# A recurrence of 512 steps: the loop over packs of 16 steps is replaced by straight-line code

## The chip, the cores and the metric

The kernel runs on one core of a Trainium2 chip. Times are device microseconds from the first to the last instruction of one execution; the median of three runs of the kernel before is 2031.42 us (2030.15 to 2033.73). Five engines work side by side, each with its own list of instructions: PE (TensorE, matmuls), DVE (VectorE), ACT (ScalarE), POOL (GpSimd) and SP, which here only issues DMAs. They meet in semaphores alone.

## The reference

For 32 sequences of 512 tokens the program computes a small language tower. Each token's embedding (128 wide) is masked, sent through one of five experts and put through one attention block with a tanh ahead of the softmax, with the input added back. What comes out is normalised and enters a gated recurrence, and the sum of the residual and a projection of the recurrence's state is the output:

```
def step(h, inp):                       # h: 32 x 256, 512 steps
    xz_t, xr_t, xc_t = inp
    z = sigmoid(xz_t + h @ Wwz.T + bwz)
    r = sigmoid(xr_t + h @ Wwr.T + bwr)
    c = tanh(xc_t + (h * r) @ Ww.T + bw)
    return z * h + (1 - z) * c
out = sigmoid(hs @ Wo.T + bo);  result = h2 + out
```

Each step needs the state that the step before it left, so the 512 steps can't be run side by side; only the input products (x with Wuz, Wur, Wu) and the output product can be done ahead or later.

## The kernel before

**Front part.** 32 sequences pass through a software pipeline (embedding, experts, attention, normalisation); it is written partly as straight-line code and partly as a loop over two sequences (`front_schedule`, L208). It leaves the scan's input in SBUF (`scan_x`) and the residual in DRAM. It is the same before and after.

**Scan.** The state is kept transposed, 256 features as two chunks of 128 partitions, 32 sequences in the free dimension. A step on PE is 64 matmuls of 128x128 weights with a 128x32 moving tile: every operand and weight is split in two fp16 parts, and the state is kept as two summands (u and zh), so that the r gate of the next step can start before the new state is summed. All of PE's scan matmuls show as line L744 (a helper) and are told apart by their operands: u_a, u_b, zh_a, zh_b (r gate), h_a, h_b (z gate), rh_a, rh_b (c gate). Between them stand the side tasks of `side` (L810): input products for the next four steps (operand scan_x, with a bias product) and the output product of the four steps before (operand w_o).

The other engines work in the same order in every step: ACT takes the sigmoid of r in two halves (L446), of z twice (L448, L450) and the tanh of c (L453); DVE and POOL form the products r*h, z*h, (1-z)*c and their fp16 parts (L629 to L657, L381 to L386). Every fourth step ACT (L462), POOL (L397) and SP (L281, L282) also finish an output tile of four steps: sigmoid, sum with the residual, a store and the load of a residual tile for later.

**How the steps are issued.** A body is 8 steps (`BODY`), the two halves of a double buffer in PSUM. `scan_schedule` (L226) is called once by each of the five engines with that engine's own body. It writes a pack of two bodies (16 steps) as straight-line code with constants, and then a loop on that engine, `Fori(1, 32)`, whose body is a pack again: 31 passes of 16 steps, 512 steps in all. Inside the loop, semaphore targets and the addresses of `scan_x`, `out` and the residual depend on the loop register; `rows` (L164) computes them by register arithmetic (`snap`) on each engine. With a plain integer in place of the register the same function returns constants, and the wait carries a constant. The closing of each engine's loop, its counter and its jump back, is recorded under L236.

Of the kernel before, what the change touches and what calls it, by code (L numbers as in the profile page):

```python
# [32 lines left out]
B, S, D, H, E = 32, 512, 128, 256, 5  # L33
# [3 lines left out]
GS = 4  # L37
GC = GS * B
BODY = 2 * GS
PACK = 2  # L40
BIG = float(2 ** 23)
L_CONST = 1e9
EXPERT_SPAN = D // E
# [8 lines left out]
def tower_kernel(nc, x_cols, table, expert_wT, expert_b, attn_w, wxT, bx, bh, whT, woT, bo, consts, out):  # L52
    h2_dram = nc.dram_tensor("residual_scratch", (B, S, D), F32, kind="Internal").ap()

    with ExitStack() as ctx:  # L55
# [108 lines left out]
        def rows(eng, n, per=1, start=0):  # L164


            cache = {}

            def at(k):
                if k not in cache:  # L170
                    value = n * per + (start + k)
                    cache[k] = value if isinstance(n, int) else eng.snap(value)
                return cache[k]
            return at
# [50 lines left out]

        def scan_schedule(eng, body):  # L226

            def pack(n):  # L230
                for i in range(PACK):
                    body(rows(eng, n, BODY * PACK, BODY * i), rows(eng, n, 2 * PACK, 2 * i),
                         rows(eng, n, 16 * PACK, 16 * i), isinstance(n, int) and i == 0)

            pack(0)
            with eng.Fori(1, S // BODY // PACK) as n:  # L236
                pack(n)

        block = ctx.enter_context(nc.Block())

# [2 lines left out]
        def _(sp):  # L243
# [40 lines left out]
            def rows_before(dram, at, q):  # L284
                return dram.rearrange("b s d -> s b d")[bass.ds(at(GS * q - BODY), GS), :, :]

            scan_schedule(sp, results)
            for q in range(2):
                sp.wait_ge(g["o_fin"], S // GS - 1 + q)
# [6 lines left out]
        def _(pool):  # L296
# [93 lines left out]
            def output(count, load, q):  # L390
# [6 lines left out]
                nc.gpsimd.tensor_tensor(fin[:, o], sig[:, o], res[:, o], ALU.add).then_inc(g["o_fin"], 1)  # L397

            scan_schedule(pool, scan)
            output(S // GS, lambda k: 16 * (S // BODY) + k, 0)  # L400


        @block.scalar
        def _(act):
# [52 lines left out]
            def output(count, used, q):  # L457
# [4 lines left out]
                nc.scalar.activation(sig[:, o], pre_o[o], ACT.Sigmoid).then_inc(g["o_sig"], 1)  # L462

            scan_schedule(act, scan)
            output(S // GS, S // GS - 2, 0)

# [448 lines left out]
```

## Time and profile before

| | |
|---|---|
| median of 3 runs | 2031.42 us (2030.15 to 2033.73) |
| profiled execution, span (the page gives no other time of it) | 2031.4 us |
| PE busy | 1856.9 us, 91% |
| DVE busy | 1637.8 us, 81% |
| POOL busy | 870.8 us, 43% |
| ACT busy | 738.8 us, 36% |
| HBM read / written | 18.78 MB / 16.78 MB |
| packets of kind instruction | q8: 356 (5.83 MB); q14: 18 (0.15 MB) |

The front part takes about the first quarter; the scan begins near 520 us and lasts to the end. Busy time is what an engine spent on its instructions; register, branch and semaphore instructions don't count as busy. A matmul's end is modelled and matmuls overlap, so a busy PE isn't a PE at its peak. "Issue" as a releaser means that the engine waited for nothing that the profile shows. Names with a q (PEldq, ACTq) are the sequencers of the engines. PEclk is the clock that PE was granted, as a share of 2.4 GHz; the other level is half of it. A packet of kind instruction brings program code to an engine.

### The profile page before, as it was taken

To read this page: it belongs to the slowest core of one execution; us is meant where nothing else is said; L and a number is where in the kernel's file an instruction comes from. 1 tells how busy PE (TensorE), PEld (TensorE's weight loads), DVE (VectorE), ACT (ScalarE), POOL (GpSimd) and SP (SyncE) were. 2 spreads that over 40 slices of the span, in tenths; PEclk is the share of its full clock that TensorE was granted. 3 is DMA by queue.
4 is the path that set the end of the run, shared out by engine and by line. 5 is a ranking of instruction groups with operands and counts; after the bars stand their busy time and mean duration, and the time that the engine had idled before them with its cause. 6 is when DMAs were issued, how large, how long until landed. Compare 5 with 4: busy or idle time off the path is not lost.

```text
span 2031.4 us, 102253 instructions
## 1 busy us (share of the span) xinstructions
PE 1856.9 (91%) x38986; PEld 1663.6 (82%) x38986; DVE 1637.8 (81%) x9579; ACT 738.8 (36%) x3618; POOL 870.8 (43%) x2278
## 2 busy tenths in 40 slices
PE   4999999998898999999999999899999999999988
PEld 3787888886797888888888888788888888888888
DVE  5877777776797888888888888878888888888887
ACT  1545454545233333333333333333333333333333
POOL 5666666661243333333333333333333333333333
PEclk8999999999999999999999999999999999999999
DMA  2111111110000000000000000000000000000000
GB/s 59 33 40 34 39 34 40 32 41 18 16 17 14 14 14 17 14 14 17 14 14 16 15 14 17 14 14 14 15 16 14 16 15 14 16 15 14 16 15 14
DMA packets 56238, 41.55 MB, mean 20 GB/s; under 512 B 3732, under 2 KB 53426, under 8 KB 55864
## 3 DMA queue, kind: packets, MB, share of 16 engines
q1 hardware_dynamic: 51768, 27.11, 4.6%
q0 software_dynamic: 4096, 8.46, 2.0%
q8 instruction: 356, 5.83, 1.2%
q14 instruction: 18, 0.15, 0.0%
HBM read 18.78 MB, written 16.78 MB: 18 GB/s over the span
## 4 chain that ended last, share of the span: by engine, by line
PE 61%; issue 9%; DVE 6%; ACT 1%; POOL 1%; DMA 0%; POOLq 0%; DVEq 0%
PE bank L744 61%; DVE u_b L651 3%; DVE u L648 2%; DVE u_a L647 2%; ACT c L453 1%; POOL rstd L349 0%; DMA emb<-table,ids_now 0%; POOL emb L311 0%; DVE xf L583 0%; PE bank L669 0%; ACT scan_x L406 0%; POOLq L55 0%; POOLq L179 0%; POOL scales L369 0%; POOL gwork L334 0%
## 5 line engine op out<-in xcount | busy, mean ns | idle before, releaser
L446 ACT ACTIVATE r<-bank 128x32 f32<-128x32 f32 x1024 | 153.0, 198 | 690.3 <-PE bank L744 690.3
L744 PE MATMUL bank<-scan_x,w_x 128*128 (+1 forms) x1548 | 372.9, 324 | 1.1 <-ACT scan_x L406 1.1
L381 POOL TENSOR_TENSOR rh<-r,h 128x32 f32<-128x32 f32 x512 | 134.4, 262 | 536.1 <-ACT r L446 536.1
L383 POOL TENSOR_TENSOR zh<-z,h 128x64 f32<-128x64 f32 x512 | 195.8, 383 | 369.4 <-ACT z L450 369.4
L744 PE MATMUL bank<-u_a,w_h 128*128 128x32 f16 x4096 | 211.4, 179 | 112.0 <-issue 111.7
L629 DVE TENSOR_TENSOR rh_a<-r,h 128x32 f16<-128x32 f32 x1024 | 181.5, 219 | 127.6 <-ACT r L446 120.8
L744 PEld LDWEIGHTS bank<-u_a,w_h 128*128 128x128 f16 x4096 | 167.2, 97 | 117.5 <-issue 114.6
L744 PEld LDWEIGHTS bank<-scan_x,w_x 128*128 128x128 f32 x1548 | 239.3, 195 | 1.8 <-ACT scan_x L406 1.5
L648 DVE TENSOR_TENSOR u<-c,omz 128x32 f32<-128x32 f32 x1024 | 240.0, 234 | 0.1
L744 PE MATMUL bank<-u_b,w_h 128*128 128x32 f16 x4096 | 207.9, 179 | 10.9
L448 ACT ACTIVATE one_less_z<-bank 128x64 f32<-128x64 f32 x512 | 115.0, 225 | 278.5 <-PE bank L744 278.5
L647 DVE TENSOR_TENSOR u_a<-c,omz 128x32 f16<-128x32 f32 x1024 | 199.2, 195 | 13.1 <-ACT c L453 0.2
L744 PEld LDWEIGHTS bank<-zh_a,w_h 128*128 128x128 f16 x4096 | 147.8, 97 | 75.4 <-DVE zh_a L641 72.6
L744 PE MATMUL bank<-rh_a,w_h 128*128 128x32 f16 x4096 | 203.8, 178 | 0.1
L639 DVE TENSOR_TENSOR omz<-one_less_z,h_unit 128x64 f32<-128x64 f32 x512 | 115.5, 226 | 95.9 <-ACT one_less_z L448 88.8
L386 POOL TENSOR_TENSOR zh_b<-zh,zh_a 128x64 f16<-128x64 f32 x512 | 174.1, 340 | 40.2 <-DVE zh_a L641 0.2
L744 PE MATMUL bank<-zh_b,w_h 128*128 128x32 f16 x4088 | 186.8, 179 | 0.0
L744 PE MATMUL bank<-rh_b,w_h 128*128 128x32 f16 x4096 | 186.6, 178 | 0.1
L651 DVE TENSOR_TENSOR u_b<-u,u_a 128x32 f16<-128x32 f32 x1024 | 185.8, 215 | 0.0
L744 PE MATMUL bank<-h_a,w_h 128*128 128x32 f16 x4096 | 183.3, 178 | 0.0
L744 PE MATMUL bank<-h_b,w_h 128*128 128x32 f16 x4096 | 183.0, 178 | 0.0
L744 PE MATMUL bank<-zh_a,w_h 128*128 128x32 f16 x4096 | 182.5, 177 | 0.3 <-ACT c L453 0.3
(112 smaller groups left out, 4427.3 us busy)
## 6 DMA issues: line engine op xcount, KB each, us to landing
residual_scratch<-h SPq DMA_DIRECT2D x32, 256.0 KB, 2.4
res<-residual_scratch SPq DMA_DIRECT2D x128, 64.0 KB
out<-fin SPq DMA_DIRECT2D x128, 64.0 KB
emb<-table,ids_now POOLq DMA_INDIRECT x128, 2.8
w_h_in<-whT SPq DMA_DIRECT2D x1, 768.0 KB, 5.5
w_x<-wxT SPq DMA_DIRECT2D x1, 384.0 KB, 3.9
w_expert_in<-expert_wT SPq DMA_DIRECT2D x1, 320.0 KB, 3.0
const<-consts SPq DMA_DIRECT2D x1, 131.5 KB, 2.5
```

The lines of the kernel that those rows point to most:

```text
L381: nc.gpsimd.tensor_tensor(rh[:, 0], r[:, 0], old[:, 0], ALU.mult).then_inc(g["rh"][0], 1)
L383: nc.gpsimd.tensor_tensor(zh[:], z[:], old, ALU.mult).then_inc(g["zh"], 1)
L386: nc.gpsimd.tensor_tensor(zh_b[:], zh[:], zh_a[:], ALU.subtract).then_inc(g["zh_b"], 1)
L446: nc.scalar.activation(r[:, m], pre_r[q][m][:, k:k + B], ACT.Sigmoid).then_inc(g["r"][m], 1)
L448: nc.scalar.activation(one_less_z[:], pre_z[q][:, :, k:k + B], ACT.Sigmoid, scale=-1.0).then_inc(g["one_less_z"], 1)
L453: nc.scalar.activation(c[:, m], pre_c[q][m][:, k:k + B], ACT.Tanh).then_inc(g["c"][m], 1)
L629: v.tensor_tensor(rh_a[:, m], r[:, m], old[:, m], ALU.mult).then_inc(g["rh_a"][m], 1)
L639: v.tensor_tensor(omz[:], one_less_z[:], h_unit[:], ALU.mult).then_inc(g["omz"], 1)
L647: v.tensor_tensor(u_a[:, m], c[:, m], omz[:, m], ALU.mult).then_inc(g["u_a"][m], 1)
L648: v.tensor_tensor(u[:, m], c[:, m], omz[:, m], ALU.mult).then_inc(g["u"][m], 1)
L651: v.tensor_tensor(u_b[:, m], u[:, m], u_a[:, m], ALU.subtract).then_inc(g["u_b"][m], 1)
L744: return mm(dst, w, x, start=first, stop=last, skip_group_check=True)
```

## The change

The pack and the loop go. Each engine's body is called 64 times with an integer, so that all 512 steps are straight-line code on every engine, with constant semaphore targets and constant addresses. The order of the work within an engine and the semaphores are the same; the steps 0 to 15 were written so already.

```diff
-PACK = 2
...
         def scan_schedule(eng, body):
-            def pack(n):
-                for i in range(PACK):
-                    body(rows(eng, n, BODY * PACK, BODY * i), rows(eng, n, 2 * PACK, 2 * i),
-                         rows(eng, n, 16 * PACK, 16 * i), isinstance(n, int) and i == 0)
-
-            pack(0)
-            with eng.Fori(1, S // BODY // PACK) as n:
-                pack(n)
+            for n in range(S // BODY):
+                body(rows(eng, BODY * n), rows(eng, 2 * n), rows(eng, 16 * n), n == 0)
```

## Rows read from the trace of the kernel before

**Rows 1.** The page's head, its busy times and PE's granted clock in 40 slices.

```profile
span 2031.4 us, 102253 instructions
...
PE 1856.9 (91%) x38986; PEld 1663.6 (82%) x38986; DVE 1637.8 (81%) x9579; ACT 738.8 (36%) x3618; POOL 870.8 (43%) x2278
...
PEclk8999999999999999999999999999999999999999
```

**Rows 2.** The page's chain of work that ended last, shares by engine.

```profile
PE 61%; issue 9%; DVE 6%; ACT 1%; POOL 1%; DMA 0%; POOLq 0%; DVEq 0%
```

**Rows 3.** Waits, 440 to 2031 us: waiter <- releaser, us in total, times, longest.

```profile
ACT r L446 <- PE bank L744: 690.3, 512, 5.6
...
PEld bank L744 <- issue: 114.7, 31, 4.6
PE bank L744 <- issue: 111.7, 30, 4.5
```

**Rows 4.** Line L236, the loop's closing: duration ns min/median/max, first and last start.

```profile
L236 ACTq COMPARE_BRANCH  x31: 40/45/50, 608.9 to 2025.5; - x31
...
L236 PEldq COMPARE_BRANCH  x31: 83/3789/4529, 609.2 to 2025.9; - x31
L236 POOLq COMPARE_BRANCH  x31: 40/45/50, 609.3 to 2025.9; - x31
...
L236 DVEq COMPARE_BRANCH  x31: 50/56/63, 610.2 to 2026.9; - x31
```

**Rows 5.** Timeline at the end of the first pass: start, us, instruction, idle before.

```profile
609.12 0.35 PE L744 MATMUL bank<-zh_a,w_h 128*128 128x32 f16 x8
...
610.15 0.23 DVE L657 TENSOR_TENSOR h_b<-h,h_a 128x64 f16<-128x64 f32 x1
...
613.63 0.39 PE L744 MATMUL bank<-u_a,w_h 128*128 128x32 f16 x8 [4.17 <-issue]
```

**Rows 6.** Timeline of ACT: the sigmoid of r, once a step.

```profile
524.55 0.29 ACT L446 ACTIVATE r<-bank 128x32 f32<-128x32 f32 x2 [3.21 <-PE bank L744]
...
529.78 0.30 ACT L446 ACTIVATE r<-bank 128x32 f32<-128x32 f32 x2 [1.10 <-PE bank L744]
532.39 0.30 ACT L446 ACTIVATE r<-bank 128x32 f32<-128x32 f32 x2 [1.10 <-PE bank L744]
...
537.60 0.30 ACT L446 ACTIVATE r<-bank 128x32 f32<-128x32 f32 x2 [1.10 <-PE bank L744]
...
540.45 0.30 ACT L446 ACTIVATE r<-bank 128x32 f32<-128x32 f32 x2 [1.17 <-PE bank L744]
...
567.04 0.30 ACT L446 ACTIVATE r<-bank 128x32 f32<-128x32 f32 x2 [1.10 <-PE bank L744]
...
614.38 0.30 ACT L446 ACTIVATE r<-bank 128x32 f32<-128x32 f32 x2 [5.32 <-PE bank L744]
...
620.70 0.30 ACT L446 ACTIVATE r<-bank 128x32 f32<-128x32 f32 x2 [1.15 <-PE bank L744]
...
655.34 0.30 ACT L446 ACTIVATE r<-bank 128x32 f32<-128x32 f32 x2 [1.10 <-PE bank L744]
...
661.42 0.30 ACT L446 ACTIVATE r<-bank 128x32 f32<-128x32 f32 x2 [4.58 <-PE bank L744]
```

**Rows 7.** Stretches of the scan: length, busy by engine, PEclk, DMA share, GB/s.

```profile
525.00:567.00 42.00, 41.26 (x1099) 38.24 (x1098) 38.54 (x254) 14.97 (x97) 16.97 (x51) 1.00 0.05 14
...
613.00:619.00 6.00, 5.37 (x129) 5.19 (x129) 3.27 (x23) 1.57 (x10) 1.26 (x5) 0.52 0.02 5
619.00:656.00 37.00, 36.70 (x965) 34.02 (x963) 34.01 (x223) 13.36 (x86) 15.62 (x46) 0.99 0.06 17
```

**Rows 8.** Tile r: duration ns min/median/max, first and last start us.

```profile
L446 ACT ACTIVATE r<-bank x1024: 197/198/198, 524.5 to 2024.3; 128x32 f32<-128x32 f32 x171
```

**Rows 9.** DMA queues, 524.5 to 609, then 620 to 2020: packets, MB, share.

```profile
q8 instruction: 17, 0.28, 1.4%
q14 instruction: 10, 0.08, 0.3%
...
q8 instruction: 325, 5.32, 1.6%
```

**Rows 10.** Waits, 525 to 609 us, the only wait of PE on issue.

```profile
PEld bank L744 <- issue: 0.2, 1, 0.2
```

## The prediction

> **What bounds the kernel now.** I read the page first, then waits, then the loop's own line, then one pass of the loop in order of time, and last the packets that carry code.
>
> The page gives 2031.4 us, PE busy 91% of it, and a granted clock of 1.0 in nearly the whole front part and 0.9 in every slice after it [rows 1]. The chain of waits puts 61% on PE's matmuls of L744, and 9%, some 183 us, on "issue": time in which an engine waited for nothing that the profile shows [rows 2]. So the recurrence is PE's to lose, and a sizeable part of the end is set by nothing that computes.
>
> The table of waits says where. In the scan PE stands idle 111.7 us on "issue", in 30 pieces, ahead of the matmuls on u_a, which are the first of a step [rows 3]. There are 512 steps but 31 passes of the loop, so 30 is the number of jumps back. The loop's own line (L236) agrees: on PE the instruction that closes a pass takes a median of 3789 ns, on ScalarE, GpSimd and VectorE 45 to 56 ns [rows 4]. Its shortest case on PE, 83 ns, must be the one that isn't taken: 31 closings, 30 waits. In order of time, PE has its last matmuls of step 31 out at 609.12, 0.35 us long, and begins the next pass at 613.63, with VectorE's last result of the old pass (610.15, 0.23 us) long there [rows 5]. That is the bound which the change addresses. ScalarE's 690.3 us on PE are the reverse side: it waits for PE in every step, up to 5.6 us where PE jumped [rows 3].
>
> **The change part by part.** The work of a step is the same instruction for instruction; what goes is the jump, the loop counter, and the register arithmetic for semaphore targets and addresses.
>
> (a) The price of a pass. ScalarE's first sigmoid of r marks each step once. Steps 0 to 15, which are written out already, go from 524.55 to 567.04: 42.49 us [rows 6]. Among them an ordinary step takes 2.61 (529.78 to 532.39), one with an output tile 2.85 (537.60 to 540.45) [rows 6]; 13 of the one and 3 of the other make 42.48. From the third step of a looped pass to its last, 620.70 to 655.34, are 34.64 us, and 10 x 2.61 + 3 x 2.85 are 34.65 [rows 6]. So undisturbed steps inside the loop cost exactly what written-out ones cost. A full pass of 16 with four output steps should take 12 x 2.61 + 4 x 2.85 = 42.72. It takes 47.04 (614.38 to 661.42) [rows 6]; over all passes PE's closing instruction goes from 609.2 to 2025.9, 30 periods of 47.22 [rows 4]. Each pass loses 4.50 us at its seam.
>
> (b) What this loss is. 111.7 / 30 = 3.72 us are PE's wait [rows 3]. The other 0.78 comes behind it: in the 6 us after the wait the granted clock is 0.52, that is the lower level of 1.2 GHz nearly throughout, and 0.99 to 1.00 in the stretches of steady work [rows 7]. PE had been idle just before. With no wait PE has no reason in these rows to lose its clock, so both parts go.
>
> (c) Sum for the jumps. Before: from the first r at 524.5 to the last at 2024.3 (that is the second half of its pair, 0.1 us later than the first) are 1499.7 us [rows 8]. After: 511 steps, 127 of them with an output tile (every fourth, save the very first), 384 x 2.61 + 127 x 2.85 = 1364.2. Difference 135.5; by the other way, 30 x 4.50 = 135.0. I take 135.4, as the r pairs stand at 1499.6.
>
> (d) The register arithmetic on all engines. I cost it at nothing either way, because (a) shows equal steps with and without it. What covers it is that ScalarE waits 1.10 us for PE ahead of r in written-out and looped steps alike [rows 6], and that PE's next matmuls are queued while the array works. If that cover failed it would already show as a longer looped step. The bound from both sides is the reading error, 0.005 us x 511 = 2.6 us.
>
> (e) What is added: code must be brought in for every step on every engine. For PE this is not new. Packets of kind instruction on q8 come steadily in the loop, 325 in 1400 us; in the written-out stretch (524.5 to 609) 17 in 84.5 us [rows 9]. For the other four it is: q14 brings 10 packets in the written-out stretch and none between 620 and 2020, where they evidently keep their loop at hand [rows 9]. After the change q14 will go on at that pace, 1364 / 84.5 x 10 = about 160 instead of 10. The price of one, by its share (0.3% of 16 engines over 84.5 us, 10 packets), is 0.4 us, so the ends are 0 and 150 x 0.4 = 60 us. I take 0, since the row nearest to it is the stretch itself: ten such packets, and its steps are 2.61 and 2.85. Cover: each engine's code is brought while it still has earlier code to run; where that fails, the step in question would be longer by some tenths of a us.
>
> (f) SP's transfers of the scan stay, with constant addresses. They wait for GpSimd's sums and nothing near the end waits for them sooner than now: nothing. Front part and tail: the same instructions, nothing.
>
> The page names no time of the profiled execution but its span, 2031.4, and the median of the runs is 2031.42, so nothing lies around it that the sum would miss. 2031.4 - 135.4 = 1896.0 us.
>
> **One rule to weigh.** The row has PE's taken jump at 3789 ns and the others' at 45 to 56 [rows 4]. The Trainium skill, Advanced Engine Details and Errata, section Control Flow Timing, gives about 108 ns for a compare and branch. By that figure 30 jumps would be worth 3 us and the sum would be 2028; the trace agrees for four engines and for PE's untaken case, and disagrees by 35 times for PE's taken one. The Trainium skill, Runtime: NRT & Kernel Launch, section Instruction fetch mechanics, offers the reason: code is brought ahead in sequence only, and a taken jump to code that is not at hand must wait for it. No row shows what PE keeps at hand; that q8 never pauses in the loop while q14 does fits it.
>
> **Rivals.**
> 1. The wait is not the jump's. The instruction that closes a pass may merely be where something else shows that returns every 16 steps on PE, such as its code arriving late once in a pass. Then only the jumps go, 30 x 0.1 us: 2028. For it: PE draws code all the time, and the four other engines jump in 0.05 us. Against it: the seam between the written-out pass and the first looped one has no jump and costs nothing (it lies inside 42.49), and from 525 to 609 no issue wait over 0.2 us stands in the table [rows 10].
> 2. The small engines stall on their new code. Each of 150 packets adds up to 0.4 us to a step: up to 60 us, 1956; half of that, 1926, if they often fall together or beside a wait for PE. For: nothing in the loop shows this traffic over a long time. Against: ten of them passed unnoticed.
> 3. Slower than before: PE's code supply falls behind when it never gets a pause of 3.7 us in which to catch up. 17 packets in 84.5 us are one per 5.0 us, each takes 1.4% x 16 x 84.5 / 17 = 1.1 us [rows 9], so the supply has four times the pace needed. If PE waited for each in full, 1364 / 84.5 x 17 = 275 packets x 1.1 = 300 us, so 2200; the point from which it decides is 0.49 us a packet. Against: no wait in 17 packets running.
>
> **How the numbers follow.** Forecast 0.90: 1896, by itself 1890 to 1902 (2.6 us of reading either way, and the runs before spread over 3.6). Rival 2: 0.05, rival 1: 0.025, rival 3: 0.015, 0.01 for what I haven't thought of. The range 1889 to 1910 takes in the forecast's own and the near end of rival 2. About 0.2% is what a measurement here can tell from no change (4 us): faster is forecast and rival 2, 0.95; same is rival 1 and a rest, 0.03; slower 0.02.
>
> **What the profile after would show.** L236 gone; PE's issue waits in the scan gone or under 0.5 us in all; granted clock 1.0 in every slice after the scan's first steps; r at 2.61 and 2.85 us throughout, the last some 1364 us after the first; q8 about 285 packets, q14 about 170. PE busy falls too, by up to 30 x 0.78 = 23 us, for want of matmuls at the lower level. Step (e) is wrong if steps longer than 2.9 us appear where q14 delivers; (b) is wrong if the clock still drops without a pause; the whole is wrong if waits of 3 to 4 us stay on PE every 16 steps.

## The result, and the profile after

The straight-line kernel takes 1903.22 us (median of 4 runs, 1902.77 to 1904.50), the kernel before 2032.58 in the same comparison: ratio 0.9362, 95% interval 0.9348 to 0.9375, some 129 us less. 1896 was forecast. The direction, the place and nearly all of the size were right; 7 us were missed, and the experiments below say where they lie. The time is inside the stated range of 1889 to 1910, but 1.2 us above the bounds that the prediction gave its own forecast (1890 to 1902).

Line numbers are 9 lower than before (L744 is now L735, L446 is L437); in the experiments they differ again, and the operands tell what is what. The page's head, PE's granted clock, the code packets and the chain of the kernel after; [rows 1, 2] are what they answer to:

```profile
span 1899.7 us, 98960 instructions
...
PE 1832.6 (96%) x38986; PEld 1638.9 (86%) x38986; DVE 1636.5 (86%) x9579; ACT 735.4 (39%) x3618; POOL 868.8 (46%) x2278
...
PEclk9999999999899999999999999999999999999999
...
q8 instruction: 291, 4.77, 1.1%
q14 instruction: 130, 1.06, 0.2%
...
PE 62%; DVE 8%; issue 4%; ACT 2%; POOL 1%; DMA 0%; POOLq 0%; DVEq 0%
```

PE does the same 38986 matmuls in 24 us less, and the chain's share on "issue" falls from 9% to 4%. Look at the clock first. The line of 40 slices can't tell the two kernels apart: a 9 stands for 90% and more, and [rows 1] has 9 in the front part and in the scan alike, so the 1.0 and 0.9 that the prediction reads from it don't stand there. The long stretches below are the finer view. Then the waits of PE in the scan (525 to 1890 us; waiter, releaser, us in total, times, longest), against [rows 3]:

```profile
PEld bank L735 <- DVE u_b L642: 23.5, 117, 0.2
PEld bank L735 <- DVE u_a L638: 5.9, 23, 0.3
PE bank L735 <- DVE u_a L638: 3.1, 16, 0.2
...
PEld bank L735 <- issue: 1.2, 8, 0.2
```

The 111.7 us of PE on issue are gone. The 1.2 us that PEld shows are over the 0.5 us that the prediction named, in 8 pieces of at most 0.2 us. 16 waits of PE's matmuls on VectorE's u_a stand there, 3.1 us in all; they belong to step 57 of each 64 (below) and are part of what the forecast left out. The long stretch of the scan (length, busy by engine, PEclk, DMA share, GB/s), first before and then after, against [rows 7], and tile r after, against [rows 8]:

```profile
609.00:2027.00 1418.00, 1295.14 (x33491) 1198.71 (x33490) 1177.82 (x7689) 466.54 (x3001) 529.09 (x1562) 0.94 0.06 15
609.00:1890.00 1281.00, 1265.40 (x33334) 1168.63 (x33334) 1170.67 (x7648) 461.32 (x2988) 525.21 (x1554) 1.00 0.06 16
```

```profile
L437 ACT ACTIVATE r<-bank x1024: 197/198/198, 523.5 to 1892.6; 128x32 f32<-128x32 f32 x171
```

The clock is 1.00 over 1281 us, where it was 0.94 in the looped part before. From the first r to the last (again less the 0.1 us by which the last is the second of its pair) are 1369.0 us, where 1364.2 were forecast and 1499.6 were before.

In the r times of this trace 30 of the 511 steps are longer than 2.61, or 2.85 with an output tile, by 0.08 us or more, 5.6 us in all, and 23 of them return every 64 steps: steps 43, 57 and 64 of each, 4.8 us together. ScalarE's r at steps 43, 57 and 64, each with the one that follows:

```profile
638.21 0.30 ACT L437 ACTIVATE r<-bank 128x32 f32<-128x32 f32 x2 [1.10 <-PE bank L735]
641.02 0.30 ACT L437 ACTIVATE r<-bank 128x32 f32<-128x32 f32 x2 [1.11 <-PE bank L735]
...
675.78 0.30 ACT L437 ACTIVATE r<-bank 128x32 f32<-128x32 f32 x2 [1.10 <-PE bank L735]
678.95 0.20 ACT L437 ACTIVATE r<-bank 128x32 f32<-128x32 f32 x1 [1.50 <-PE bank L735]
...
694.84 0.30 ACT L437 ACTIVATE r<-bank 128x32 f32<-128x32 f32 x2 [1.10 <-PE bank L735]
697.53 0.30 ACT L437 ACTIVATE r<-bank 128x32 f32<-128x32 f32 x2 [1.19 <-PE bank L735]
```

2.81, 3.17 and 2.69 us. The timeline inside step 57 says who was late:

```profile
677.00 0.28 ACT L444 ACTIVATE c<-bank 128x32 f32<-128x32 f32 x2
...
677.54 0.28 DVE L638 TENSOR_TENSOR u_a<-c,omz 128x32 f16<-128x32 f32 x1 [0.34 <-ACT c L444]
...
677.88 0.27 PE L735 MATMUL bank<-u_a,w_h 128*128 128x32 f16 x4 [0.19 <-DVE u_a L638]
```

ScalarE's c comes at 677.00 and VectorE's u_a only at 677.54; in the step before, 674.39 and 674.62. The profile puts 0.34 us of VectorE's idle time on ScalarE, which had been done: here the name of the releaser is the nearest event and not the cause. VectorE has 1152 instructions in 64 steps, 18 a step (its waits for semaphores that are recorded by themselves included). Counted from 0 at the scan's first, the late one is number 11 of each 128 in all 23 cases: at step 43 the second half of rh_b, at step 57 u_a, at step 64 its second half. That is 8 KB of code if 128 instructions are one of q14's packets (130 packets, 1.06 MB).

### The profile page after: what moved, and what is told of

Its sections match the earlier page's. It is cut to its first block, busy times and chain, and to the rows that moved or that the text cites. A ratio compares the mean times of both kernels' runs of the same rounds, so it can differ in the third digit from the quotient of the medians.

```text
span 1899.7 us, 98960 instructions
## 1 busy us (share of the span) xinstructions
PE 1832.6 (96%) x38986; PEld 1638.9 (86%) x38986; DVE 1636.5 (86%) x9579; ACT 735.4 (39%) x3618; POOL 868.8 (46%) x2278
## 3 DMA queue, kind: packets, MB, share of 16 engines
q14 instruction: 130, 1.06, 0.2%
## 4 chain that ended last, share of the span: by engine, by line
PE 62%; DVE 8%; issue 4%; ACT 2%; POOL 1%; DMA 0%; POOLq 0%; DVEq 0%
PE bank L735 62%; DVE u_b L642 3%; DVE u_a L638 2%; DVE u L639 2%; ACT c L444 1%; POOL rstd L340 0%; DMA emb<-table,ids_now 0%; POOL emb L302 0%; DVE xf L574 0%; POOL zh_b L377 0%; POOL zh L374 0%; PE bank L660 0%; ACT one_less_z L439 0%; ACT scan_x L397 0%; ACT z L441 0%
## 5 line engine op out<-in xcount | busy, mean ns | idle before, releaser
L437 ACT ACTIVATE r<-bank 128x32 f32<-128x32 f32 x1024 | 152.6, 198 | 578.4 <-PE bank L735 578.4
L735 PE MATMUL bank<-scan_x,w_x 128*128 128x128 f32 x1548 | 362.9, 317 | 1.1 <-ACT scan_x L397 1.1
L735 PEld LDWEIGHTS bank<-scan_x,w_x 128*128 128x128 f32 x1548 | 232.4, 190 | 1.8 <-ACT scan_x L397 1.5
L735 PE MATMUL bank<-u_a,w_h 128*128 128x32 f16 x4096 | 216.5, 178 | 3.8 <-DVE u_a L638 3.1
L735 PE MATMUL bank<-u_b,w_h 128*128 128x32 f16 x4096 | 207.9, 178 | 11.8
L735 PEld LDWEIGHTS bank<-zh_a,w_h 128*128 128x128 f16 x4096 | 142.5, 96 | 79.4 <-DVE zh_a L632 78.2
L735 PE MATMUL bank<-rh_a,w_h 128*128 128x32 f16 x4096 | 201.6, 176 | 0.1
L735 PE MATMUL bank<-rh_b,w_h 128*128 128x32 f16 x4096 | 187.9, 177 | 0.3
L735 PE MATMUL bank<-zh_b,w_h 128*128 128x32 f16 x4088 | 186.3, 178 | 0.4
L735 PE MATMUL bank<-h_a,w_h 128*128 128x32 f16 x4096 | 181.2, 176 | 0.0
L735 PE MATMUL bank<-h_b,w_h 128*128 128x32 f16 x4096 | 180.6, 176 | 0.0
L735 PE MATMUL bank<-zh_a,w_h 128*128 128x32 f16 x4096 | 179.8, 176 | 0.3 <-ACT c L444 0.3
L735 PEld LDWEIGHTS bank<-u_a,w_h 128*128 128x128 f16 x4096 | 171.5, 96 | 8.3 <-DVE u_a L638 5.9
```

The source lines that it names most:

```text
L437: nc.scalar.activation(r[:, m], pre_r[q][m][:, k:k + B], ACT.Sigmoid).then_inc(g["r"][m], 1)
L735: return mm(dst, w, x, start=first, stop=last, skip_group_check=True)
```

## The experiments

They come in three comparisons, each on one chip with the kernel before beside it; kernels are compared within one, or by their ratio to the kernel before. A seam is the place where one pass of a loop, or one block of 128 instructions, ends and the next begins.

**The kernel after as it is** (first comparison). No edit.

> The straight-line kernel as it is, beside the others on one chip. Both theories: time 1903 us, span 1900, 30 steps of the 511 longer than 2.61 or 2.85 by 0.09 to 0.32 us, 5.6 us in all, returning every 64 steps.

1903.71 us, span 1900.2, the same 23 steps. It serves as the yardstick.

**PE alone straight.** `scan_schedule` gets a switch and keeps pack and loop beside the straight form:

```diff
-            scan_schedule(pe, scan)
+            scan_schedule(pe, scan, True)
```

> PE alone straight, the other four engines back in the loop of 16 steps. Theory S (the whole gain is PE's missing jump, and the 5.6 us of long steps are VectorE's, paid where its own new code comes in): the long steps go, q14 falls from 130 packets to about 18, time 5 to 6 us below the straight-line kernel of this comparison, 1897. Rival P (the long steps are PE's, from its own code packets): time as the straight-line kernel's, 1903. Rival J (the other engines' jumps also cost something on the path): 1903 to 1910.

1903.97 us, ratio 0.9363 against 0.9364 of the straight-line kernel: the whole gain is there with PE's loop alone undone. q14 falls to 18 and the three kinds of long steps are gone, so these were not PE's. But no time came back, since in their place every 16th step is longer (ScalarE's r at steps 47, 48 and 49):

```profile
651.78 0.30 ACT L448 ACTIVATE r<-bank 128x32 f32<-128x32 f32 x2 [1.10 <-PE bank L746]
...
654.40 0.30 ACT L448 ACTIVATE r<-bank 128x32 f32<-128x32 f32 x2 [1.10 <-PE bank L746]
...
657.21 0.30 ACT L448 ACTIVATE r<-bank 128x32 f32<-128x32 f32 x2 [1.11 <-PE bank L746]
```

2.62, then 2.81: 0.2 us at each seam of the other engines' loops. Theory S was right that the long steps come with the other engines' straight code and wrong by 7 us on the time; rival J is what the steps show.

**VectorE alone in the loop**, the same switch on its line:

```diff
-            scan_schedule(dve, scan)
+            scan_schedule(dve, scan, False)
```

> VectorE alone back in the loop of 16 steps, the other four straight. Theory S: as with PE alone straight, 1897, and no long steps but a few of under 0.1 us. If the long steps are ScalarE's or GpSimd's: 1903. If VectorE's jump back (30 of them) is on the path by 0.2 us each: 1903 again, but with the excess at every 16th step in place of every 64th.

1905.18 us, with the excess of 0.2 us at every 16th step: the third case. So the seam of VectorE's loop and VectorE's new code cost nearly the same here: by the r times 5.9 us for 30 seams against 4.8. Before the change little of these 0.2 us showed: a seam cost 4.50 us there, and 4.40 with PE alone in the loop (further below).

**A shorter loop**: 8 steps in place of 16 on all engines, so that PE jumps twice as often over half the code. Two bodies are written out ahead.

```diff
-PACK = 2
+PACK = 1
...
             pack(0)
-            with eng.Fori(1, S // BODY // PACK) as n:
+            pack(1)
+            with eng.Fori(2, S // BODY // PACK) as n:
```

> All five engines loop over 8 steps in place of 16 (16 steps written out first, then 62 passes, 61 jumps). Theory K (PE's jump is dear only because its loop of 16 steps is longer than what it keeps at hand; 8 steps are half of it): PE's closing instruction takes about 0.2 us, as in the front part's short loop, q8 in the scan falls from 325 packets to some 20, clock near 1.0, time 1895 to 1912. Theory J (every taken jump of PE costs its 4.5 us in this scan): 61 x 4.5 = 275 over 1897, 2170.

1914.15 us with 61 taken jumps, where 30 had cost 135. The loop's closing on PE (duration ns min/median/max), against [rows 4], and the code packets of the whole kernel, 356 before:

```profile
L239 PEldq COMPARE_BRANCH  x62: 83/215/217, 586.9 to 1906.5; - x62
...
L239 DVEq COMPARE_BRANCH  x62: 50/56/63, 587.9 to 1907.5; - x62
```

```profile
q8 instruction: 21, 0.34, 0.1%
```

0.215 us in place of 3.8, and q8 is silent in the loop. Theory K, 2 us above its range: each seam now makes two steps longer, 0.18 and 0.10 us (690.79, 693.39, 696.18, 698.90 are the r times around one), 61 x 0.28 = 17. In these runs a jump is dear on PE only where the loop is longer than what PE keeps; 8 steps fit and 16 don't. PE's register instructions are no fewer here (22 in 16 steps against 20 in the loop of 16), so they weren't what it waited for. The Trainium skill, Runtime: NRT & Kernel Launch, section Instruction fetch mechanics, says that a taken jump to code outside the window that is held must wait until that code is fetched. The trace agrees: 3789 ns for the jump with packets on q8, 215 without.

**PE alone in the loop**, the other four straight:

```diff
-            scan_schedule(pe, scan)
+            scan_schedule(pe, scan, False)
```

> PE alone back in the loop of 16 steps, the other four engines straight. Theory S (the loss is PE's jump): 30 waits of 3.7 us and the slow clock behind them are all back, 2033 plus up to 5 us for VectorE's seams, 2033 to 2039. Rival: the wait comes from five engines jumping and asking for code together; then PE's waits are shorter and the time lies well below, 1950 to 2010.

2035.01 us, 1.0041 (1.0026 to 1.0057) of the kernel before. PE's waits are all back with only one engine jumping (below). The time is 7.9 us above the kernel before, 2027.11 on this chip; the long steps away from PE's seams make 4.9 of them, and the rest is open.

```profile
PE bank L746 <- issue: 107.9, 30, 4.3
```

**A longer loop**: 64 steps, 6 taken jumps.

```diff
-PACK = 2
+PACK = 8
```

> All engines in a loop of 64 steps, 64 written out ahead, 7 passes, 6 taken jumps. Theory (price per taken jump of PE, 4.5 us with the clock): 1904 + 6 x 4.5 = 1931, within 4. Rival (price by the amount of code, as much per step as in the loop of 16): 2033. If a jump over four times as much code costs more: above 1940.

1946.34 us, span of the profiled run 1946.4: 46 us above the straight-line kernel's 1900.2, 7.7 a jump and not 4.5. The price goes neither by the amount of code nor by the number of jumps alone. PE's first matmuls behind the first jump:

```profile
869.54 0.36 PE L746 MATMUL bank<-u_a,w_h 128*128 128x32 f16 x7 [3.48 <-issue]
872.82 0.19 PE L746 MATMUL bank<-u_a,w_h 128*128 128x32 f16 x1 [2.92 <-issue]
```

PE waits 3.48 us, gets seven matmuls out, and waits 2.92 us again; in the records of the packets one of 16 KB on q8 starts at 866.9 and the next at 870.5. It reads as if the loop's first instruction lay near the end of a packet, so that two cold ones come one after the other. That reading was not tested by moving the code.

**The seams moved**: 54 small fills of VectorE ahead of the scan, where it waits for PE.

```diff
+            for i in range(54):
+                v.memset(pad[:, i:i + 1], 0.0)
             scan_schedule(dve, scan)
```

> The straight-line kernel with 54 small fills on VectorE ahead of the scan, where VectorE waits for PE; they move all its later code by 54 instructions, three steps of 18. Theory S (the long steps are seams of VectorE's code, every 128 instructions): time the same within 0.2%, and the long steps move three earlier, from 43, 57 and 64 of each 64 to 40, 54 and 61. Rival (they belong to the step's place in the scan or to PE's code): they stay.

1901.69 us, span 1900.2. The long steps stand at 40, 54 and 61 of each 64. Step 40:

```profile
631.22 0.30 ACT L438 ACTIVATE r<-bank 128x32 f32<-128x32 f32 x2 [1.10 <-PE bank L738]
634.03 0.30 ACT L438 ACTIVATE r<-bank 128x32 f32<-128x32 f32 x2 [1.11 <-PE bank L738]
```

2.81, where step 40 was an ordinary one. What makes a step long is the place of VectorE's code.

**The seams aligned**: two fills in every seventh step make 7 steps 128 instructions, so that each seam falls on the same instruction, h_a.

```diff
+                    if now % 7 == 2 and now > 15:
+                        for i in range(2):
+                            v.memset(pad[:, now // 7 * 2 + i:now // 7 * 2 + i + 1], 0.0)
                     dve.wait_ge(g["one_less_z"], now)
```

> The straight-line kernel with two small fills on VectorE in every seventh step, ahead of the product omz, where VectorE waits for ScalarE some 0.15 us. Seven steps are then 128 instructions, and every seam falls on the sum h_a, which showed no delay. Theory S: the three kinds of long steps go, 5.3 us less; the fills cost between nothing and 71 x 0.12 = 8.5 us; I expect 1899 to 1901. Rival: each seam costs its 0.2 to 0.3 us wherever it falls once all fall alike: 73 x 0.25, 1915 or so.

1897.53 us, 4.2 us below the kernel with the seams merely moved, and 6 steps of the 511 are long, 0.7 us in all: 35, 82 and 152, and the same three 256 steps later. They stand in the straight-line kernel and with VectorE alone in the loop too, and not with PE alone straight, so they belong to new code of ScalarE, GpSimd or SyncE. Since the kernel before ran at another level on this chip (2027.11), it was run again beside the straight-line kernel:

> The straight-line kernel once more, beside the one with VectorE's seams aligned, on one chip: 1903 us.

> The straight-line kernel with two small fills of VectorE in every seventh step, once more, beside the straight-line kernel itself on one chip. By the steps of both traces 5.3 us less; 1898 to 1899 where the other has 1903. If a fill costs on the path what a seam saves: no difference.

1903.71 us (ratio 0.9366, 0.9354 to 0.9379) and 1897.91 us (0.9340, 0.9327 to 0.9353): 5.8 us less by the medians and 4.5 by the r times of the two traces (1368.8 and 1364.3), the fastest of all versions. Tile r in the aligned kernel:

```profile
L438 ACT ACTIVATE r<-bank x1024: 197/198/198, 524.6 to 1889.0; 128x32 f32<-128x32 f32 x171
```

1364.3 us from first to last: the forecast's 384 x 2.61 + 127 x 2.85 = 1364.2. The fills (59 ns each) cost nothing that shows.

**Idle without a jump**: the straight-line kernel, with VectorE made late by two reductions behind every 16th step.

```diff
                     v.tensor_tensor(h_b[:], new, h_a[:], ALU.subtract).then_inc(g["h_b"], 1)
+                    if now % 16 == 0 and now < S:
+                        v.tensor_reduce(w_max, flat, AX_X, ALU.max)
+                        v.tensor_reduce(w_min, flat, AX_X, ALU.min)
```

> The straight-line kernel with two reductions over 1536 elements (1.74 us each in the front part) added on VectorE behind every 16th step, 31 times: PE must wait some 3.4 us at the places where it used to jump, without any jump. If the slow clock behind PE's wait came from idleness alone: 31 x (3.4 + 0.8), 1903 + 130 = 2033, the granted clock down in 31 places. If the jump itself was needed for it: 31 x 3.4, 2009, the clock at 1.0 throughout.

2020.76 us, 117 more than the straight-line kernel beside it, 3.78 for each of 31. PE's wait, and the stretches behind the first one:

```profile
PE bank L738 <- DVE rh_a L620: 93.5, 31, 3.0
```

```profile
570.00:576.00 6.00, 5.27 (x118) 5.06 (x119) 4.84 (x32) 1.38 (x9) 1.66 (x5) 0.53 0.01 3
576.00:613.00 37.00, 36.70 (x972) 34.01 (x972) 33.94 (x224) 13.40 (x87) 15.18 (x45) 1.00 0.07 18
```

The wait was 3.0 and not the 3.4 expected, which puts the time between the two figures; 3.78 - 3.02 = 0.76 us remain behind each, with the clock at 0.53 for 6 us and back to 1.00. Without any jump that is the picture of [rows 7] (0.52) and the size of step (b)'s 0.78.

## Why the prediction was right, and where it was off

**(a), (c) the price of a pass: right.** Undisturbed steps are 2.61 and 2.85 in the kernel after too; PE alone straight gives the whole gain, and PE alone looped has 4.40 us a pass of the 4.50 back.

**(b) wait and clock: right**, both shown: 107.9 us of waits with PE alone looped, and 0.76 us a time from idleness alone.

**(d) register arithmetic at nothing: right as far as tested.** Where loops remain, steps inside them are 2.61; what these loops do cost, 0.2 us, comes once a pass, at the seam.

**(e) new code on the small engines at nothing: the step that failed**, in size. It should have been 4.8 us (1369.0 - 1364.2), of which the reading error that the prediction allowed (2.6) can't be the whole. The prediction took 0 "since the row nearest to it is the stretch itself: ten such packets, and its steps are 2.61 and 2.85". That was read from steps 0 to 15 alone. The same stretch goes on to step 31, and there the trace of before has two steps that say otherwise, 21 (with an output tile) and 28:

```profile
580.33 0.30 ACT L446 ACTIVATE r<-bank 128x32 f32<-128x32 f32 x2 [1.10 <-PE bank L744]
583.37 0.30 ACT L446 ACTIVATE r<-bank 128x32 f32<-128x32 f32 x2 [1.33 <-PE bank L744]
...
599.26 0.30 ACT L446 ACTIVATE r<-bank 128x32 f32<-128x32 f32 x2 [1.10 <-PE bank L744]
602.10 0.30 ACT L446 ACTIVATE r<-bank 128x32 f32<-128x32 f32 x2 [1.12 <-PE bank L744]
```

3.04 and 2.84: 0.19 and 0.23 us too long, the first time that VectorE runs this code. The late instructions are number 395 and 523 of VectorE's record from the scan's first on, register instructions counted: 128 apart, and number 11 of their 128 like those above. They go in later passes. Both steps are also long with VectorE alone looped, and neither with PE alone looped. Two such in 32 steps, 0.42 us, would have given 512 / 32 x 0.42 = 6.7 us, near the 5.6 that came. Rival 2 was thus right that the small engines lose time on new code, at a tenth of its price: of VectorE's 72 seams only the 23 on rh_b and u_a, which PE awaits, are seen. The prediction's own sign for an error in (e) came too, if by a loose measure: the eight steps of 3.17 us or so are over its 2.9. The time is in the range because the range took in the near end of rival 2. The packet on q14 beside it is not what is waited for either: in step 57 VectorE is late at 677.2 to 677.5, and the packet starts at 678.2, after that. How the 0.3 us come about is open. The Trainium skill, Runtime: NRT & Kernel Launch, section Instruction fetch mechanics, calls the cost of crossing from one block of code to the next mostly hidden; it speaks of blocks of 16 KiB. Here the packets on q14 have 8 KB; six of nine kinds of VectorE's seams agree, three don't.

The count of packets was off as well, 122 on q14 in the scan and not 160: the kernel after brings 8 in the same 84.5 us (523.5 to 608), not 10. Why the kernel before brought two more there was not looked into.

**The rule on jumps.** By the 108 ns that the prediction took from the Trainium skill, Advanced Engine Details and Errata, section Control Flow Timing, the change would have been worth 3 us, the time of rival 1. It was not; and where the prediction says that the trace agrees for four engines, their 40 to 63 ns are about half of the figure. The short loop shows where PE comes nearer: its jump over code at hand takes 215 ns. The prediction says that no row shows what PE keeps at hand, but the trace of before has one that bears on it. The short loop of the front part (L215) closes 12 times on PE:

```profile
L215 PEldq COMPARE_BRANCH  x12: 76/208/239, 129.5 to 447.5; - x12
```

With 208 ns there against 3789 in the scan, the price was not that of any taken jump on PE, and that much could have been read before the change.

Rival 3 has nothing for it: PE's waits on issue are 1.2 us over the scan, with 282 packets on q8 there (275 forecast).

**Time and span.** The forecast set the span equal to the time. The profiled run of the kernel after took 1902.78 with a span of 1899.7: 3.1 us lie around it. Some lay around it before as well, 1.9 us in every run of the kernel before beside the experiments; the prediction had set the span of one run beside the median of three. So the 7.2 us between forecast and median are 4.8 of long steps, 3.1 around the span, 0.4 between that run and the median, less 1.0 by which the scan began earlier.

## What to carry to other kernels

A wait on "issue" that comes once per pass, beside an engine's closing instruction of microseconds, is the price of a loop whose code that engine doesn't keep; write that engine's part straight or make its loop short enough, and let the others be. Look at the code packets: a queue that never falls silent in a loop marks the engine. Before costing new code at nothing, look at the first pass of a loop, where each engine meets its code for the first time.

## What was not expected of the hardware

At every 128th instruction of VectorE's new code a step can become up to 0.32 us longer; what shows depends on which instruction it is (23 of 72 cases), and two 59 ns fills in every seventh step took 4 to 6 us off the kernel. The seam of a loop on VectorE costs about 0.2 us on the path, though its closing instruction takes 56 ns. And a jump on PE can be paid twice, 3.5 and 2.9 us, as in the loop of 64 steps.
